# Ranking the edges straight from PSUM, and node stages with wider operations in a deeper pipeline

### Which function is being tuned?

```python
edge_index = jnp.stack([src, dst])
h = jnp.maximum(_layernorm(x, axis=-1), 0.0)
x = x + _L0_gnn_ref(h, node_vec1, node_vec1_n2, node_vec1_n3, edge_attr_4, edge_attr_10, src, dst, ...)
h = jnp.maximum(_layernorm(x, axis=-1), 0.0)
x = x + _L1_gnn_ref(h, edge_attr_3, edge_attr_64, ..., edge_index)
# _L0_gnn_ref: linear mixes of h (scaled by node_attr, node_crystal_attr) are gathered by edge_src, multiplied by
# edge weights, summed with segment_sum(edge_feat, edge_dst), and mixed again by node; sym_mask scales that result
# _L1_gnn_ref: the same kind of layer, gathered by dst and summed with segment_sum(tp, src)
```

### Which lines change?

Ranking takes pairs of batches (10 columns of edges at once, 157 pairs, twenty classes of running counts in four PSUM banks). The matrix of the first matmul has 2^19 on its diagonal, so an edge's own entry stands above all others: VectorE reads half of a pair by a maximum straight from PSUM, ScalarE the other half by a relu with bias -2^19 and a running sum. Nothing is multiplied by the one-hot, GpSimd makes none of it, and VectorE makes a pair's in one operation, with the class as innermost axis. To advance a bank takes two matmuls instead of one. Counting works for twenty classes.
In `before_gnn0` the results for both attributes lie side by side in PSUM: ScalarE scales the first half, VectorE adds the second in one operation of 2 x 160; the mixes are eight matmul passes of half the width instead of four. ScalarE also makes the masked attributes, which are stored with the base. Each engine works on blocks one to four apart. `between` reads those masked attributes with the base, combines in two operations of 160 instead of four, and orders each engine's work anew.

```diff
-    n = cols // RANKED
+    n = cols // PAIR                # PAIR = 10, CLASSED = 20
...
-            def advance(g, u, k):
-                pe.wait_ge(read, g + 1)
-                nc.tensor.matmul(ranks_ps[u % 2][:, 0:W], C["not_before"][:, :], hot[u][:, :], start=False, stop=True,
-                                 skip_group_check=True).then_inc(advanced, 1)
-            def rank_batch(g, u, k):
-                if not before(g, 2):
-                    advance(*shifted(g, u, k, -2))
-                pe.wait_ge(hot_ready, g + 1)
-                pe.wait_ge(pool_hot, g + 1)
-                nc.tensor.matmul(ranks_ps[u % 2][:, 0:W], C["before"][:, :], hot[u][:, :], start=False, stop=True,
-                                 skip_group_check=True).then_inc(ranked, 1)
+        def half(x, h):
+            return x[:, :, h * RANKED:(h + 1) * RANKED]
...
+            def advance(q, u, k, h):
+                for weights in (C["later"], C["same"]):
+                    last_ = nc.tensor.matmul(ranks_ps[u % 2][h][:, 0:W], weights[:, :], half(hot[u], h), start=False, stop=True,
+                                             skip_group_check=True)
+                last_.then_inc(advanced, 1)
+            def rank_pair(q, u, k):
+                pe.wait_ge(hot_ready, q + 1)
+                for h in range(2):
+                    if not before(q, 2):
+                        pe.wait_ge(read[h], q - 1)
+                        advance(*shifted(q, u, k, -2), h)
+                    nc.tensor.matmul(ranks_ps[u % 2][h][:, 0:W], C["before"][:, :], half(hot[u], h), start=False, stop=True,
+                                     skip_group_check=True).then_inc(ranked[h], 1)
...
-                for c in range(BY_ACT):
-                    last_ = nc.scalar.activation(picked[u][:, c * nb:(c + 1) * nb], picked[u][:, c * nb:(c + 1) * nb], ACT.Copy,
-                                                 accum_out=place[:, bass.ds(g * RANKED + c, 1)])
+                act.wait_ge(ranked[1], q + 1)
+                ranks = ranks_ps[u % 2][1][:, 0:W].rearrange("p (b c) -> p b c", c=RANKED)
+                for c in range(RANKED):
+                    last_ = nc.scalar.activation(unread[u % 2][:, c, :], ranks[:, :, c], ACT.Relu, bias=less[:, :],
+                                                 accum_out=place[:, bass.ds(q * PAIR + RANKED + c, 1)])
+                last_.then_inc(read[1], 1)
...
-                nc.vector.tensor_tensor(picked[u][:, :], ranks_ps[u % 2][:, 0:W], hot[u][:, :], ALU.mult).then_inc(read, 1)
...
+                nc.vector.tensor_tensor(hot[u][:, :, :], C["block_ramp"][:, :, :], bcast(blk[:, bass.ds(q * PAIR, PAIR)], 1, nb),
+                                        ALU.is_equal).then_inc(hot_ready, 1)
...
+                nc.vector.tensor_reduce(place[:, bass.ds(q * PAIR, RANKED)],
+                                        ranks_ps[u % 2][0][:, 0:W].rearrange("p (b c) -> p c b", c=RANKED), AXX, ALU.max)\
+                    .then_inc(read[0], 1)
...
+def exists(b, nb):
+    return not isinstance(b, int) or 0 <= b < nb
+def pipeline(eng, nb, tail, step):
+    loop_blocks(eng, nb, step)
+    for b in range(nb, nb + tail):
+        step(b, b % LONG_UNROLL, b // LONG_UNROLL)
...
 def before_gnn0
-                nc.vector.tensor_scalar(t2[:, :, 0:MS], s4[:, :, 0, :], at[u][:, 0:1], None, ALU.mult)
-                nc.vector.tensor_scalar(t2[:, :, MS:D], v4[:, :, 0, :], at[u][:, 0:1], None, ALU.mult).then_inc(halves, 1)
... (four scalar_tensor_tensor of 64 or 96 columns)
+                nc.vector.scalar_tensor_tensor(out, part(v, 1), at[u][:, 1:2], tmp[v][:, :, :], ALU.mult, ALU.add).then_inc(sums, 1)
...
+                nc.scalar.activation(tmp[u % 2][:, :, :], part(u % 2, 0), ACT.Copy, scale=at[u][:, 0:1]).then_inc(halves, 1)
...
-                nc.tensor.matmul(sps[v][:, 0:4 * MS], hT[v][0:MS, 0:P], Wn["s0"][0:MS, :], start=True, stop=True)
-                nc.tensor.matmul(vps[v][:, 0:4 * 96], hT[v][0:96, P:2 * P], Wn["v0"][0:96, :], start=True, stop=True).then_inc(mm, 1)
+                for i in range(2):
+                    out = mps[v][:, i * BANK:i * BANK + 2 * D].rearrange("p (a f) -> p a f", a=2)
+                    nc.tensor.matmul(out[:, :, 0:MS], hT[v][0:MS, 0:P],
+                                     Wn["s0"][0:MS, i * 2 * MS:(i + 1) * 2 * MS].rearrange("k (a f) -> k a f", a=2),
+                                     start=True, stop=True)
+                    last_ = nc.tensor.matmul(out[:, :, MS:D], hT[v][0:96, P:2 * P],
+                                             Wn["v0"][0:96, i * 192:(i + 1) * 192].rearrange("k (a f) -> k a f", a=2),
+                                             start=True, stop=True)
...  (VectorE: stats(b), invert(b-1), aggregate(b), norm(b-1), mix(b-4); TensorE: transpose_h(b-2), mix(b-3))
 def between
+                nc.vector.scalar_tensor_tensor(xo[u][:, :], ops[v][:, 0:D], bs[u][:, D:D + 1], bs[u][:, 0:D], ALU.mult, ALU.add)\
+                    .then_inc(first, 1)
...  (TensorE per step, before: transpose_sums(b+1), mix_sums(b), transpose_h(b-1), mix_h(b-2);
...   after: transpose_h(b-2), transpose_sums(b+1), mix_h(b-2), mix_sums(b+1))
```

More of the change, by code:

```diff
@@ L16 @@
 TILES = 4
-RANKED, BY_ACT, BY_POOL = 5, 4, 3
+RANKED = 5
+PAIR, CLASSED = 2 * RANKED, 4 * RANKED
+BEYOND = float(1 << 19)
 UNROLL = 4
@@ L181, in _ @@
                       allow_small_or_imprecise_dtypes=True).then_inc(done, 1)
[L182 to L188, removed]
+            pool.wait_ge(done, 8)
 def examine_destinations(nc, C, dst_and_end, cols, nb, n_edges, count, unsorted):
@@ L315, in count_edges @@
         offset, since, own_class = a.sb("offset", [P, K]), a.sb("since", [P, K]), a.sb("own_class", [P, K])
-        own_sums, counts = a.sb("own_sums", [K * nh, K, LO]), a.sb("counts", [K * nh, LO])
-        spread = a.sb("spread", [K * nh, K, nh * LO])
-        sums_ps = a.ps("sums")
+        own_sums, counts = ([a.sb(f"{name}{v}", shape) for v in range(2)] for name, shape in (
+            ("own_sums", [K * nh, K, LO]), ("counts", [K * nh, LO])))
+        spread = [a.sb(f"spread{v}", [K * nh, K, nh * LO]) for v in range(2)]
+        sums_ps = [a.ps(f"sums{v}") for v in range(2)]
         CLASSES = 4
-        total_ps = [a.ps(f"total{i}") for i in range(-(-K // CLASSES))]
+        total_ps = [[a.ps(f"total{v}_{i}") for i in range(-(-K // CLASSES))] for v in range(2)]
         loaded, ch, offset_ready, hot_ready, summed, spread_ready, totalled = (
@@ L344, in _ @@
                 for g in range(*part(i)):
-                    last_ = nc.tensor.matmul(sums_ps[0:K * nh, 0:K * LO],
+                    last_ = nc.tensor.matmul(sums_ps[g % 2][0:K * nh, 0:K * LO],
                                              hot_high[:, g * K:(g + 1) * K, :].rearrange("p c h -> p (c h)"),
                                              hot_low[:, g * K:(g + 1) * K, :].rearrange("p c l -> p (c l)"),
-                                             start=g == 0, stop=g == n - 1)
+                                             start=g < 2, stop=g >= n - 2)
             last_.then_inc(summed, 1)
[L350 to L356, removed]
+            for v in range(2):
+                pe.wait_ge(spread_ready, v + 1)
+                for i in range(len(total_ps[v])):
+                    m = min(CLASSES, K - i * CLASSES)
+                    last_ = nc.tensor.matmul(total_ps[v][i][:, 0:m * nh * LO], C["ones_f32"][0:K * nh, :],
+                                             spread[v][:, i * CLASSES:i * CLASSES + m, :].rearrange("p c b -> p (c b)"),
+                                             start=True, stop=True)
+                last_.then_inc(totalled, 1)
         @block.vector
@@ L391, in _ @@
[L391 to L396, removed]
+            for v in range(2):
+                link(nc.vector.tensor_tensor(own_sums[v][:, :, :], sums_ps[v][0:K * nh, 0:K * LO].rearrange("p (c l) -> p c l", c=K),
+                                             bcast(own_class[0:K * nh, :], 2, LO), ALU.mult))
+                link(nc.vector.tensor_reduce(counts[v][:, :], own_sums[v][:, :, :].rearrange("p c l -> p l c"), AXX, ALU.add))
+                nc.vector.tensor_tensor(spread[v][:, :, :].rearrange("p c (h l) -> p (c h) l", h=nh), bcast(counts[v][:, :], 1, K * nh),
+                                        bcast(C["ident"][0:K * nh, 0:K * nh], 2, LO), ALU.mult).then_inc(spread_ready, 1)
@@ new lines, in _ @@
+            for v in range(2):
+                dve.wait_ge(totalled, v + 1)
+                for i in range(len(total_ps[v])):
+                    m = min(CLASSES, K - i * CLASSES)
+                    c0 = v * K + i * CLASSES
+                    link(nc.vector.tensor_copy(total[:, c0 * nb:(c0 + m) * nb].rearrange("p (c b) -> p c b", c=m),
+                                               total_ps[v][i][:, 0:m * nh * LO].rearrange("p (c b) -> p c b", c=m)[:, :, 0:nb]))
```

(224 more changed lines are left out.)

159 lines of the change are left out of this document (68 added, 91 removed).

### What does the profiler show before the change?

How to read it: one execution, slowest core, us unless ns; L and a number is a source line. 1 busy time by engine, 2 the same in 40 slices (tenths; PEclk the granted TensorE clock), 3 DMA queues, 4 the chain that set the end, 5 groups by cost and what they waited for, 6 DMA issues and landing times. The chain is left out here.

```text
span 7769.5 us, 174997 instructions
## 1 busy us (share of the span) xinstructions
PE 6984.0 (90%) x30149; PEld 4670.5 (60%) x30149; DVE 6191.8 (80%) x17132; ACT 4788.5 (62%) x18402; POOL 4207.0 (54%) x4977
## 2 busy tenths in 40 slices
PE   3661989999999999989989999999999799999997
PEld 1000335555555555558778888888888655555556
DVE  5776868888888888854468777777777699999994
ACT  2772227777777777743345555455555499999993
POOL 3992347777777777732267777777777600000002
PEclk7555559999999999975599999999999899999999
DMA  0003223333333333563356666666565388888878
GB/s 20 0 0 114 75 66 74 76 77 80 81 82 84 86 86 89 80 80 117 105 170 189 187 187 183 184 182 183 176 181 173 87 251 252 251 253 252 257 242 273
DMA packets 1133142, 1085.69 MB, mean 140 GB/s; under 512 B 419408, under 2 KB 1040756, under 8 KB 1132364
## 3 DMA queue, kind: packets, MB, share of 16 engines
q1 hardware_dynamic: 938972, 630.56, 29.5%
q0 software_dynamic: 194096, 454.39, 19.3%
HBM read 724.70 MB, written 622.82 MB: 173 GB/s over the span
## 5 line engine op out<-in xcount | busy, mean ns | idle before, releaser
L2039 POOL DMA_INDIRECT rows_by_source<-route_row,route_at x1760 | 1734.7, 986 | 572.7 <-issue 531.3
L1536 POOL DMA_INDIRECT edge_gath<-x,edge_src x1760 | 1710.8, 972 | 591.9 <-issue 531.3
L2167 PE MATMUL edge_a<-edge_row,edge_hot 128*128 128x384 f32 x3904 | 1328.2, 494 | 80.8 <-ACT edge_row L2108 76.3
L2108 ACT ACTIVATE edge_row<-edge_row 128x32 f32<-128x32 f32 x5856 | 1270.7, 308 | 134.8 <-DMA edge_row<-rows_by_source 131.1
L1674 PE MATMUL edge_a<-edge_msg,edge_hot 128*128 128x384 f32 x3520 | 1262.8, 502 | 0.7 <-DVE edge_acc L1611 0.7
L2167 PEld LDWEIGHTS edge_a<-edge_row,edge_hot 128*128 128x128 f32 x3904 | 702.9, 189 | 705.6 <-issue 261.4
L1674 PEld LDWEIGHTS edge_a<-edge_msg,edge_hot 128*128 128x128 f32 x3520 | 637.3, 191 | 701.1 <-issue 350.1
L1567 ACT ACTIVATE edge_msg<-edge_ws,edge_ids 128x64 f32<-128x64 f32 x3520 | 882.7, 336 | 1.1 <-DVE edge_ws L1646 1.1
L1435 POOL DMA_DIRECT2D out<-node_out x98 | 53.0, 541 | 1513.7 <-DVE node_out L1373 1507.4
L1991 PE MATMUL route_w<-all_fc,route_hid 128*128 128x224 f32 x3520 | 744.1, 354 | 0.3
L1690 PEld LDWEIGHTS edge_w<-all_fc,edge_hid 100*128 100x128 f32 x3520 | 601.9, 191 | 152.5 <-ACT edge_hid L1575 38.3
(11 more groups left out here) (272 smaller groups left out, 13447.4 us busy)
## 6 DMA issues: line engine op xcount, KB each, us to landing
edge_row<-rows_by_source SPq DMA_DIRECT2D x488, 650.0 KB
agg<-edge_acc SPq DMA_DIRECT2D x1368, 192.0 KB
route_node<-mixed SPq DMA_DIRECT2D x880, 80.0 KB
route_feat<-in_feat SPq DMA_DIRECT2D x880, 64.0 KB
node_agg<-agg SPq DMA_DIRECT2D x196, 192.0 KB
edge_gath<-x,edge_src POOLq DMA_INDIRECT x1760
rows_by_source<-route_row,route_at POOLq DMA_INDIRECT x1760
mixed<-node_mixed POOLq DMA_DIRECT2D x98, 176.0 KB
```

The costliest lines, as they stand in the source:

```text
L1536: pool.indirect_dma_start(out=gath[u % SLOTS][:, j, :], out_offset=None, in_=x1, in_offset=bass.IndirectOffsetOnAxis(ap=src[u][:, j:j + 1] ...
L2039: pool.indirect_dma_start(out=rows_b, out_offset=bass.IndirectOffsetOnAxis(ap=at[u][:, j:j + 1], axis=0), in_=row[u][:, j, :], in_offset=N ...
L2108: last_ = nc.scalar.activation(triple(u, YSH)[:, j, c, :], row[u][:, j, B_Y:B_Y + MV], ACT.Copy, scale=direction(u, c, c + 1)[:, j, :])
L2167: last_ = nc.tensor.matmul(aps[u][:, 0:AGG1], hot[v][:, j, :], row[u][:, j, B_W2V:WIDE], start=j == 0, stop=j == TILES - 1)
```

### How long did it take before?

| | us |
|---|---|
| median of 3 runs | 7808.56 (7806.35 to 7811.46) |
| profiled execution | 7772.35 |
| its span in the trace | 7769.5 |

### What happened to the run time?

Run time went down by 2.5%.

The change takes the kernel from 7807.79 to 7610.6 us (medians of 4 runs each, 7603.72 to 7617.07 after): ratio 0.9747, 95% interval 0.973 to 0.9764, 197 us less. The profiled execution took 7617.07 us, with a span of 7615.5.

A forecast was written before the change was run, and what follows sets the result against it. GpSimd was taken to bound ranking, TensorE at 1.2 GHz both node stages. 7808 - 190 (ranking) + 25 (first node stage) - 20 (second) gave about 7620 us, 7600 with the chance of the higher clock; range 7290 to 7690.

The forecast's parts named there:

- GpSimd bounded ranking before, and goes: Ranking: GpSimd, busy all of its stretch (942 one-hot pieces, 491.8 us), bounds it; the change takes GpSimd out.
- Fed without waits, TensorE reaches 2.4 GHz in ranking: Ranking: TensorE's matmuls, 385 us at 1.2 GHz, take half at 2.4 GHz, which it should reach without waits.
- Ranking near 300 us: Ranking: ScalarE or VectorE bound it near 300 us; it gives back about 190 us, 105 if the clock stays low.
- VectorE's one-hot of 980: Ranking: 1.17 us or less by the 0.352 us for 196; with the maximum at most 289 us for 157 pairs.
- Counting twenty classes costs 12 us: Counting for the ranking: twenty classes cost some 12 us more.
- VectorE's work in the node stages is off the path: Both node stages: TensorE at 1.2 GHz bounds them, so the new VectorE work is off that path.
- The first node stage loses 25 us to changes between 64-row and 96-row weights: before_gnn0: three changes of 0.30 us, not one, less waits: 0.3 us more a block of 98, plus 25 us.
- the 0.3 us of waits a block: before_gnn0: TensorE's waits of about 0.3 us a block go with the change.
- The second node stage wins 20 us: Second node stage: it keeps its matmuls and wins about 20 us.
- The node stages' clock stays low: Both node stages: TensorE stays at 1.2 GHz, held more likely than a lifted clock.
- the other case: Both node stages: denser TensorE work lifts the clock, blocks fall to VectorE's two us, minus 130 and minus 220; less likely.
- Runs of five might halve the speed of the reads and make it slower: Ranking matmuls: one-hot reads at half speed at 1.2 GHz, ranking 770 us, total about 8080; slower given 0.05.

### Why the prediction came out right in its sum, with three terms off

The main cause of the gain is ranking: it fell from 498.7 to 267.3 us, 231 less, and with the new counting and ranking alone, both node stages left as they were, the kernel took 0.9682 of the time before, against 0.9747 for the full change. The node stages gave part of it back.

- **GpSimd bounded ranking before, and goes.** Right. It was busy without a break (942 pieces in 491.8 us) and now does nothing there; ScalarE, with 0.6 us of idle time in 254.8, sets the pace of 1.62 us a pair.
- **Fed without waits, TensorE reaches 2.4 GHz in ranking.** Right. From 159.7 us it ran without a wait, and after 163.3 us the matmuls came every 0.257 us instead of 0.408. At the lower clock the 934 products alone need 381 us.
- **Ranking near 300 us.** The mechanism was right and the size off by 30 us: the term that was mis-sized is VectorE's one-hot of 980, put at up to 1.17 us, measured at 0.67. The 1.17 does not follow from the 0.352 us for 196 elements as they stand, which in proportion give 1.76 us and, with the maximum, 381 us for all pairs and not "at most 289"; it takes a fixed part of each operation that the prediction does not state. With ten classes as innermost run the rate was well over double the old one; with an innermost run of five the operation took 1.23 us. So VectorE was not the bound, ScalarE was.
- **Counting twenty classes costs 12 us.** Right in size: the first ranking product starts 14.9 us later.
- **VectorE's work in the node stages is off the path.** Right. In a stretch of 50 us of the first stage it fell from 40.95 to 21.88 us busy, and the stage did not get shorter.
- **The first node stage loses 25 us to changes between 64-row and 96-row weights.** The mechanism was right, the size too small: it lost 45. A block went from 3.26 to 3.72 us. The gap of 0.30 us is there at each of the three changes, two more than before; what failed is the 0.3 us of waits a block that were to be won back. There were only about 0.1 us of them: TensorE was busy 49.26 of 50 us there, and columns and gaps alone make 3.17 of the 3.26 us. (The prediction's 0.3 us more a block would also be 29 us over 98 blocks, not 25.) With the same four products in the order 64, 64, 96, 96 a block took 3.13 us and the kernel 60 us less than the full change.
- **The second node stage wins 20 us.** Wrong: 4.60 us a block before and 4.61 after, plus 2 us in all. The prediction names no wait that would give these 20 us, and TensorE was busy 100 of 100 us there. What it loses are gaps around the 64-row product, 0.59 us a block, and six passes of 64 columns, which take 1.18 us for 0.64 us of columns; the new order leaves both as they were.
- **The node stages' clock stays low.** Right for this change: 0.50 in both. How near the other case lay was not seen: with the 64-row products made over 96 rows, the extra weights zero, TensorE ran without those gaps, its clock rose to 2.4 GHz in both stages, a block fell to 1.77 and 2.53 us (about 146 and 203 us less a stage than before the change, against the 130 and 220 that the prediction gave this case; its two us a block would have been 123 and 255), and the kernel took 0.9229 of the time before.
- **Runs of five might halve the speed of the reads and make it slower.** They cost TensorE a quarter at 2.4 GHz (0.257 us against 0.207 with the columns in a row) and nothing at 1.2, where the spacing was the 0.408 of the columns; ScalarE's pace hid it.

The two misses on the node stages (42 us too optimistic together) and the mis-sized ranking (26 us too pessimistic, counting included) nearly cancelled. That the forecast sum of about 7620 us lies within 10 us of the 7610.6 measured is luck: the same four terms as the two traces have them add up to 169 us less, about 7639, and the rest is no term of the prediction.

On the gaps, the Trainium skill, "TensorEngine Tiling (Array Packing)", section on tiling modes, key properties, says that a change of tiling mode drains TensorE, and lists 64 rows as a mode of its own. The traces agree: 0.30 us at 1.2 GHz for a change between 64 and 96 rows, none between products of equal rows, and none between 96 and 128 rows once no product of 64 rows was left. No run here tells a drain from a weight load that could not be hidden.

### What carries over to other kernels?

When a stage's TensorE is full at the lower clock, count its columns: here 2.57 us of columns stood in a block of 3.72, and what lay between came from the products of 64 rows, not from a wait for any other engine. Order products by their number of rows, or pad with zero rows, before shortening operations on engines that do not set the pace: padding 64 rows to 96 in the two node stages, on top of the change, took off 400 us, twice the 197 of the whole change. And before an engine's work is moved, see which of the rest will bound: taking GpSimd out was worth 231 us because ScalarE, VectorE and a faster TensorE all needed less than it did.

### What did the runs show of the hardware?

- Padding matmuls from 64 to 96 rows with zeros made them faster: 3.72 to 1.77 us a block in one stage, 4.61 to 2.53 in the other, as the gaps of 0.30 us went and the clock rose from 1.2 to 2.4 GHz. Ordering the products by rows, with gaps of 0.60 us a block left of 1.18, gave 3.13 us a block at 1.2 GHz; whether the gaps or the 64 rows held the clock is open. The second stage, which counts as 100 of 100 us busy, stayed at 0.50 through all its length, before and after.
- A matmul reading bf16 columns in runs of five with gaps of five took 0.257 us for 490 columns at 2.4 GHz, 0.207 in a row; at 1.2 GHz 0.408, the time of the columns.
- The same comparison of 980 bf16 elements on VectorE took 0.67 us with an innermost run of ten and 1.23 us with one of five, written in two halves.
